# The depthwise convolution at the end of a four-layer kernel: its taps on four engines, one straight line of sixteen groups

### What is the reference?

```python
def _L3_conv_ref(x, kernel):
    mask = jnp.ones((n, n, 1), dtype=kernel.dtype).at[n // 2, n // 2, 0].set(0.0)
    k = kernel * mask
    k_hwio = k[:, :, None, :]
    out = jax.lax.conv_general_dilated(x, k_hwio, window_strides=(1, 1), padding='SAME', dimension_numbers=('NHWC', 'HWIO', 'NHWC'), feature_group_count=ch)
    return out + x
```

### What does the change do?

The eight taps are shared out anew. The two taps straight above and below (dx = 1) become diagonal matrices, and TensorE multiplies the image by them while it transposes the sum back; the list DIAG is made from all taps with dx = 1 other than the middle one, so it holds two. ScalarE multiplies (0, 0) and (0, 2). GpSimd adds those two products and the middle pixel into part. VectorE adds the other four taps to part. The reference's identity thus enters through GpSimd. The image has no padding columns (windows are cut to 63 columns instead), there is one image for each batch, and all sixteen groups stand in one program without loops, with four buffers for loads and three for part.

```diff
+    GROUPS_ALL = B * G
+    X_SLOTS = 4
+    TAPS = [(dy, dx) for dy in range(3) for dx in range(3) if (dy, dx) != (1, 1)]
+    DIAG = [(dy, dx) for dy, dx in TAPS if dx == 1]
+    PROD, SUMS = [(0, 0), (0, 2)], [(1, 0), (1, 2), (2, 0), (2, 2)]
+    PARTS = 3
+    NS, NPR, NPS = len(SUMS) * KC, len(PROD) * KC, len(PROD) * KC
...
-        image = sb("image", [P, KC, NP * NP])
-        x_in = [sb(f"x_in{k}", [P, 4, E]) for k in range(2)]
-        acc = [sb(f"acc{k}", [P, KC, BANK]) for k in range(2)]
-        prod = [sb(f"prod{k}", [P, 2, KC, BANK]) for k in range(2)]
+        diag = sb("diag", [P, KC, len(DIAG), P])
+        image = [sb(f"image{b}", [P, KC, NP * N]) for b in range(B)]
+        x_in = [sb(f"x_in{k}", [P, 4, E]) for k in range(X_SLOTS)]
+        prod = [sb(f"prod{k}", [P, len(PROD), KC, BANK]) for k in range(2)]
+        part = [sb(f"part{k}", [P, KC, BANK]) for k in range(PARTS)]
...
+        def window(g, k, dy, dx):
+            first = (g % G) * 8 + dy
+            return img[g // G][:, k, first:first + 8, max(dx - 1, 0):min(N + dx - 1, N)]
+        def rows(of, dx=1):
+            return of.rearrange("p (r c) -> p r c", c=N)[:, :, max(1 - dx, 0):min(N + 1 - dx, N)]
+        def rows_ready(g):
+            return (g + 1 if g % G == G - 1 else g + 2) * KC
...
+                def load(g):
+                    if g >= X_SLOTS:
+                        sp.wait_ge(xT_mm, g - X_SLOTS + 1)
+                    sp.dma_start(x_in[g % X_SLOTS][:, :, :], toks[g // G, g % G].rearrange("(t p) c -> p t c", p=P)
+                                 ).then_inc(x_loaded[g % X_SLOTS], 16)
+
+                for g in range(2):
+                    load(g)
                 for k in range(KC):
-                    sp.dma_start(tap[:, k, :], taps.rearrange("a b (k p) -> k p (a b)", p=P)[k], allow_slow_non_contiguous=True).then_inc(s["taps_in"], 16)
-                sp.wait_ge(s["taps_in"], 16 * KC + CREDIT)
+                    sp.dma_start(tap[:, k, :], taps.rearrange("a b (k p) -> k p (a b)", p=P)[k], allow_slow_non_contiguous=True).then_inc(taps_in, 16)
+                for g in range(2, X_SLOTS):
+                    load(g)
+                for g in range(GROUPS_ALL):
+                    if g + X_SLOTS < GROUPS_ALL:
+                        load(g + X_SLOTS)
+                    sp.wait_ge(back_copy, g + 1)
+                    sp.dma_start(out_toks[g // G, g % G].rearrange("(t p) c -> p t c", p=P), tile[g % 2][:, :, :]).then_inc(stored[g % 2], 16)
+                for k in range(2):
+                    sp.wait_ge(stored[k], GROUPS_ALL // 2 * 16)
...
+            @block.tensor
+            def _(pe):
+                def into_image(g):
+                    pe.wait_ge(x_loaded[g % X_SLOTS], (g // X_SLOTS + 1) * 16)
+                    if g >= 2:
+                        pe.wait_ge(image_copy, (g - 1) * KC)
+                    for k in range(KC):
+                        for t in range(4):
+                            mm = nc.tensor.transpose(psum[:, 2 * (g % 2) + k, t * P:t * P + P], x_in[g % X_SLOTS][:, t, k * P:k * P + P], eye)
+                    mm.then_inc(xT_mm, 1)
+                def back(g):
+                    if g >= 2:
+                        pe.wait_ge(back_copy, g - 1)
+                    if g == 0:
+                        pe.wait_ge(diag_made, KC * len(DIAG))
+                    pe.wait_ge(image_copy, rows_ready(g))
+                    pe.wait_ge(summed, (g + 1) * NS)
+                    for t in range(4):
+                        for k in range(KC):
+                            to = psum[:, 4 + 2 * (g % 2) + t // 2, (t % 2) * E + k * P:(t % 2) * E + k * P + P]
+                            nc.tensor.transpose(to, part[g % PARTS][:, k, t * P:t * P + P], eye)
+                            for q, (dy, dx) in enumerate(DIAG):
+                                first = (g % G) * 8 + 2 * t + dy
+                                mm = nc.tensor.matmul(to, image[g // G][:, k, first * N:first * N + P], diag[:, k, q, :],
+                                                      start=False, stop=(q == len(DIAG) - 1), skip_group_check=True)
+                    mm.then_inc(back_mm, 1)
+                for g in range(3):
+                    into_image(g)
+                for g in range(GROUPS_ALL):
+                    if g + 3 < GROUPS_ALL:
+                        into_image(g + 3)
+                    back(g)
+            @block.scalar
+            def _(act):
+                def into_image(g):
+                    act.wait_ge(xT_mm, g + 1)
+                    for k in range(KC):
+                        nc.scalar.activation(window(g, k, 1, 1), rows(psum[:, 2 * (g % 2) + k, :]), ACT.Copy).then_inc(image_copy, 1)
+                def multiply(g):
+                    act.wait_ge(image_copy, rows_ready(g))
+                    if g >= 2:
+                        act.wait_ge(parts, (g - 1) * NPS)
+                    for q, (dy, dx) in enumerate(PROD):
+                        for k in range(KC):
+                            nc.scalar.activation(rows(prod[g % 2][:, q, k, :], dx), window(g, k, dy, dx), ACT.Copy,
+                                                 scale=tap[:, k, dy * 3 + dx:dy * 3 + dx + 1]).then_inc(products, 1)
+                def send(g):
+                    act.wait_ge(back_mm, g + 1)
+                    if g >= 2:
+                        act.wait_ge(stored[g % 2], g // 2 * 16)
+                    nc.scalar.activation(tile[g % 2][:, :, :].rearrange("p t c -> p (t c)"),
+                                         psum[:, 4 + 2 * (g % 2):6 + 2 * (g % 2), :].rearrange("p a n -> p (a n)"), ACT.Copy
+                                         ).then_inc(back_copy, 1)
+                act.wait_ge(cleared, B * 2 + 2 * len(PROD))
+                for g in range(2):
+                    into_image(g)
+                act.wait_ge(taps_in, 16 * KC)
+                multiply(0)
+                into_image(2)
+                multiply(1)
+                for k in range(KC):
+                    for q, (dy, dx) in enumerate(DIAG):
+                        nc.scalar.activation(diag[:, k, q, :], eye, ACT.Copy, scale=tap[:, k, dy * 3 + dx:dy * 3 + dx + 1]
+                                             ).then_inc(diag_made, 1)
+                for g in range(GROUPS_ALL):
+                    if g + 3 < GROUPS_ALL:
+                        into_image(g + 3)
+                    if g + 2 < GROUPS_ALL:
+                        multiply(g + 2)
+                    if g >= 1:
+                        send(g - 1)
+                send(GROUPS_ALL - 1)
 
             @block.gpsimd
             def _(pool):
-                nc.gpsimd.memset(image[:, 0, :], 0.0).then_inc(s["cleared"], 1)
+                for g in range(GROUPS_ALL):
+                    for k in range(KC):
+                        pool.wait_ge(products, g * NPR + k + 1)
+                        if g >= PARTS:
+                            pool.wait_ge(back_mm, g - PARTS + 1)
+                        nc.gpsimd.tensor_tensor(rows(part[g % PARTS][:, k, :]), rows(prod[g % 2][:, 0, k, :]), window(g, k, 1, 1), ALU.add
+                                                ).then_inc(parts, 1)
+                    for k in range(KC):
+                        pool.wait_ge(products, g * NPR + KC + k + 1)
+                        pool.wait_ge(parts, g * NPS + k + 1)
+                        nc.gpsimd.tensor_tensor(part[g % PARTS][:, k, :], part[g % PARTS][:, k, :], prod[g % 2][:, 1, k, :], ALU.add
+                                                ).then_inc(parts, 1)
 
             @block.vector
             def _(dve):
-                nc.vector.memset(image[:, 1, :], 0.0).then_inc(s["cleared"], 1)
-                dve.wait_ge(s["cleared"], 2 + CREDIT)
...
-        PROD = TAPS[-2:]
-        SUMS = TAPS[:-2]
-        with nc.Fori(0, B) as b:
...
+                for im in img:
+                    for edge in (im[:, :, 0, :], im[:, :, NP - 1, :]):
+                        nc.vector.memset(edge, 0.0).then_inc(cleared, 1)
+                for p in prod:
+                    for q, (_dy, dx) in enumerate(PROD):
+                        nc.vector.memset(p[:, q, :, :].rearrange("p k (r c) -> p k r c", c=N)[:, :, :, 0 if dx == 0 else N - 1], 0.0
+                                         ).then_inc(cleared, 1)
+                dve.wait_ge(cleared, B * 2 + 2 * len(PROD))
+                dve.wait_ge(taps_in, 16 * KC)
+                for g in range(GROUPS_ALL):
+                    dve.wait_ge(image_copy, rows_ready(g))
+                    for a, (dy, dx) in enumerate(SUMS):
+                        for k in range(KC):
+                            if a:
+                                dve.wait_ge(summed, g * NS + (a - 1) * KC + k + 1)
+                            else:
+                                dve.wait_ge(parts, g * NPS + KC + k + 1)
+                            nc.vector.scalar_tensor_tensor(
```

(42 more changed lines are left out.)

### What does the profiler show before the change?

How to read it: one execution, slowest core, us unless ns; L and a number is a source line. 1 busy time by engine, 2 the same in 40 slices (tenths; PEclk the granted TensorE clock), 3 DMA queues, 4 the chain that set the end, 5 groups by cost and what they waited for, 6 DMA issues and landing times. The chain is left out here.

```text
span 4878.2 us, 211646 instructions
## 1 busy us (share of the span) xinstructions
PE 4541.5 (93%) x88144; PEld 3832.1 (79%) x88144; DVE 3454.6 (71%) x5697; ACT 2387.2 (49%) x6168; POOL 2174.4 (45%) x1145
## 2 busy tenths in 40 slices
PE   8899978999969999999899999998899979999967
PEld 7788867888846888888578888886788867788856
DVE  3799954899845666666656666663699953899966
ACT  4577744667623333333233333333577744677633
POOL 0799941999941000000310000000599960999920
PEclk9999999999989999999999999999999989999978
DMA  3000021000021000000200000002000012000012
GB/s 91 19 25 26 25 61 48 24 25 25 24 85 49 13 16 16 13 16 13 91 30 16 14 15 16 16 10 80 27 26 25 25 46 63 24 25 26 25 60 86
DMA packets 189072, 165.77 MB, mean 34 GB/s; under 512 B 26577, under 2 KB 183761, under 8 KB 188881
## 3 DMA queue, kind: packets, MB, share of 16 engines
q1 hardware_dynamic: 188880, 163.09, 11.2%
HBM read 112.69 MB, written 50.33 MB: 33 GB/s over the span
## 5 line engine op out<-in xcount | busy, mean ns | idle before, releaser
L844 POOL TENSOR_TENSOR tri_work<-tri_v,tri_work 128x1024 f32<-128x1024 f32 x768 | 1802.9, 2377 | 71.4 <-PE tri_psum L587 68.9
L763 DVE TENSOR_TENSOR tri_work<-tri_v,tri_psum 128x1024 f32<-128x1024 f32 x1280 | 1502.9, 1216 | 180.4 <-PE tri_psum L587 166.2
L587 PE MATMUL tri_psum<-tri_work 128*32 128x64 f32 x65536 | 1111.7, 221 | 47.5 <-issue 27.3
L587 PEld LDWEIGHTS tri_psum<-tri_work 128*32 128x32 f32 x65536 | 968.6, 110 | 207.6 <-issue 81.3
L1285 ACT ACTIVATE global_work<-global_psum 128x512 f32<-128x512 f32 x512 | 305.7, 597 | 996.0 <-PE global_psum L1244 996.0
L1263 PE MATMUL global_psum<-global_v_parts,global_pT_high 128*128 128x512 f32 x2048 | 767.4, 409 | 5.1 <-DVE global_pT_low L1344 4.6
L1363 POOL TENSOR_TENSOR global_work<-global_work,global_bp 128x256 f32<-128x256 f32 x64 | 45.9, 736 | 1569.5 <-DVE global_work L1320 1559.1
L1326 DVE TENSOR_REDUCE global_work<-global_work 128x1 f32<-128x512 f32 x512 | 349.5, 683 | 432.5 <-ACT global_work L1285 432.5
L1266 PE MATMUL global_psum<-global_v_parts,global_pT_low 128*128 128x256 f32 x2048 | 573.6, 280 | 0.0
L1263 PEld LDWEIGHTS global_psum<-global_v_parts,global_pT_high 128*128 128x128 f32 x2048 | 384.3, 188 | 97.0 <-DVE global_pT_low L1344 20.2
L1244 PE MATMUL global_psum<-global_k_high,global_q_high 128*128 128x512 f32 x1024 | 419.4, 410 | 15.4 <-DVE global_q_low L1303 12.6
(11 more groups left out here) (135 smaller groups left out, 6999.5 us busy)
## 6 DMA issues: line engine op xcount, KB each, us to landing
tri_work<-in_x SPq DMA_DIRECT2D x192, 128.0 KB, 2.0
tri_work<-x SPq DMA_DIRECT2D x192, 128.0 KB, 2.0
x<-tri_work SPq DMA_DIRECT2D x128, 128.0 KB, 1.7
tri_work<-in_x SPq DMA_DIRECT2D x128, 64.0 KB, 2.2
global_work<-x SPq DMA_DIRECT2D x16, 512.0 KB, 4.5
xn<-global_work SPq DMA_DIRECT2D x16, 512.0 KB, 5.0
qT<-global_work SPq DMA_DIRECT2D x32, 256.0 KB, 2.1
global_work<-qT SPq DMA_DIRECT2D x64, 128.0 KB, 2.2
```

The source lines that it names most:

```text
L587: mm = nc.tensor.matmul(psum[32 * g:32 * g + 32, OW, to:to + N], v1_diag[:, at_diag:at_diag + 32], src[:, at_ * N:at_ * N + N], start=(u = ...
L763: nc.vector.tensor_tensor(prod_d[k % 2].rearrange("p (d j) -> p d j", d=CU), v2[:, c:c + CU, :], psum[:, A[n.slot], head * N:(head + 1) * ...
L844: nc.gpsimd.tensor_tensor(prod_p[k % 2].rearrange("p (d j) -> p d j", d=CU), v2[:, c:c + CU, :], a_sb[n.slot][:, h * N:(h + 1) * N].unsque ...
```

### How long did it take before?

| what | value |
|---|---|
| time, median of 3 runs | 4877.38 us (4875.4 to 4878.2) |
| profiled execution, its own time | 4879.9 us |
| its span in the trace | 4878.2 us |
| mean granted TensorE clock | 0.967 |
| busy, TensorE / VectorE / ScalarE / GpSimd | 93% / 71% / 49% / 45% of the span |
| convolution: first DMA issue to the end | 4693.62 to 4878.2 us |
| its first transpose | 4702.98 us |

### Faster or slower?

Change in run time: +0.18%.

The kernel after took 4886.19 us (median of 17 runs, 4879.36 to 4895.26) against 4877.27 us before (17 runs): a ratio of 1.0018, 95% interval 1.0011 to 1.0026. It became slower by about 9 us.

A forecast was written before the change was run, and what follows sets the result against it. TensorE was to bound the convolution: 16 x 7.1 = 114 us, plus 20 filling, 3 first group at half clock, 8 last store: 145 us, 40 less than now; 8 kept back, 32 gained: 4845 us, range 4832 to 4866.

The forecast's parts named there:

- TensorE becomes the limit: In the convolution: TensorE at 7.1 us a group, more than VectorE's 5.9, so sixteen groups take 114 us.
- allowed 8 us for it: Kept back from the 40 us gain for stalls, from a ring spanning three groups, and for drops of the clock.
- not the limit: GpSimd's four additions a group in the convolution: about 1.2 us each, 4.8 us a group.
- the ring of three groups: In the convolution, from transposing through ScalarE, GpSimd and VectorE to TensorE: nearly 7 us a group.
- the forecast's sum for VectorE: In the convolution, four of twelve multiply-adds leave VectorE: 16 x 8 x 0.74 = 95 us remain.
- 16 + 24 x 2 = 64 records: TensorE's records for a convolution group after the change, up from 56; at 111 ns each, 7.1 us.
- Twelve times 743 ns: VectorE's pace in the convolution before the change: 8.9 us a group, 143 us for sixteen groups.
- The way to end slower: Waiting TensorE stays at half clock: 14.2 us a group, sixteen 227 us, kernel about 4945 us; chance of slower 0.05.
- the refill between the batches: VectorE stands still about 18 us between the convolution's batches while the pipeline drains and refills; the change removes it.

### Why was the prediction wrong?

The forecast was 4845 us, 32 us faster, on the view that TensorE becomes the limit with 7.1 us a group. The kernel became 9 us slower.

**The main cause: a ring of one group.** The forecast saw a ring "from transposing through ScalarE, GpSimd and VectorE to TensorE" that spans three groups and allowed 8 us for it. It overlooked a shorter one that the change itself closed, by letting ScalarE copy the image three groups ahead instead of two. A load is issued behind the store of an earlier group; that store waits for ScalarE's copy out of PSUM; and on ScalarE this copy stands behind the image copy that needs the load before. One turn (load 4.7 us, transposes 2.0, image copy 1.1, products 2.5, copy out 0.9, issues 0.4) took 11.8 us and let one group pass, against the 7.1 us of the forecast and about 8.8 us in the steady part of the kernel before (68 multiply-adds, twelve a group, from 4725 to 4775 us). Ten such turns are 46 us more than ten groups at 7.1 us; the whole miss is 41 us. Issuing the store three places later, and nothing else, brought the kernel from a ratio of 1.0018 to 0.9960, 4857.97 us; giving ScalarE the copy out first, and nothing else, to 0.9967, 4861.08 us. Either cut is worth 25 to 28 us, and the load no longer waits for the group just before it.

**The second limit: GpSimd and VectorE do not add side by side at their own speeds.** The forecast priced a multiply-add at 0.74 us with VectorE alone on the data, and an addition at 1.2 us, "not the limit". While both worked, a multiply-add took 1.73 us and an addition up to 1.70 us. In the turns of the short ring they seldom met (842 ns on average, 4730 to 4840 us), so this was hidden. With the short ring cut, the limit was the ring of three groups that the forecast had seen, but at 9.5 us a group and not "nearly 7": of its 28 us for three groups, eight multiply-adds took 13.3 us, where eight alone take 5.4. Reducing GpSimd's additions to an eighth as well, the rest of the sums left out, took the kernel to 4811.28 us (ratio 0.9861); with memsets in the place of the other seven eighths it took 4815.31 us (0.9883) and the multiply-adds stayed at 0.76 us. By the ratios some 38 us hang on the two slowing each other and 10 us more, not clear of noise, on the length of GpSimd's work; with the short ring in place the small additions gained only 8 to 10 us in all.

The Trainium skill, on the page "SBUF — State Buffer", section "Who interferes with whom", says that a VectorE instruction with two SBUF inputs contends with a GpSimd instruction that reads SBUF, and not with one that only writes it. The runs agree: 1.73 us beside additions, 0.76 us beside memsets. By that rule the forecast's sum for VectorE could not stand wherever both work at once, since every multiply-add of the change reads the image and part, and every addition reads products and the image or part.

**TensorE's count was too high.** "16 + 24 x 2 = 64 records" took three products for each of the eight blocks of a group; there are two taps, so it is 16 + 16 x 2 = 48 (the trace has 512 records of products, 32 a group). At 111 ns that is 5.3 us, not 7.1. The error made the forecast time longer and so partly hid how far off its waits were: by its own prices VectorE, at 5.9 us, was the limit, and the sum would have been about 19 us shorter. With the ring cut and most of GpSimd's sums left out the kernel ran at 5.4 us a group.

**VectorE's pace before was right by luck.** Twelve times 743 ns gave 8.9 us a group, and 8.8 us was measured. But 743 ns is how long one multiply-add lasts; they follow each other every 0.67 us (107.3 us for 160), so twelve take 8.0 us, and the rest was waiting: VectorE was busy 44.77 of 50 us (4725 to 4775 us).

**The way to end slower had the right sign for the wrong reason.** The forecast's one way to lose, at 4945 us, had TensorE as the limit at half clock. TensorE did have a granted clock of 0.80 on average (4730 to 4840 us), but it was busy only 71.9 of these 110 us and waited for loads; what the clock adds to a turn of the ring is, by an estimate, 0.9 us, the transposes of 1.98 instead of 1.04 us.

**What held:** the refill between the batches is gone, VectorE has a third fewer multiply-adds, and with the two limits gone the kernel is 67 us under the one before (4811.28 against 4878.43 us). That kernel leaves out most of GpSimd's sums, so how much of the 67 us a kernel that does all the work could keep, beyond the 17 to 20 us that either reordering brings, is not shown.

### What carries over to other kernels?

When a change deepens the look-ahead, follow each transfer back through its issuing queue: what stands in front of it there, which engine ends that wait, and what that engine does first. If the answer comes back to the transfer before, the buffers beyond one do not help, and the ring passes one tile a turn. Before work is moved to GpSimd, ask what VectorE reads at the same time: take its price from a row where both read, or plan for the two taking turns; and when one limit is removed and the gain is half of what it should be, look for the next beneath it.

### What did the runs show of the hardware?

VectorE and GpSimd, each with two inputs in SBUF, fell into step: 1729 ns for a multiply-add of 128 x 504 and 1527 to 1700 ns for an addition of 128 x 512 in the same stretch (4787 to 4799 us with the store issued later). Alone a multiply-add lasts about 0.74 us and the next follows after 0.67 us, and an addition takes 1.25 us. The pair together got one of each through in about 1.7 us, little less than one after the other (1.9 us). Memsets on GpSimd (737 ns for 128 x 768) left the multiply-adds at 757 ns.

TensorE's granted clock was low after its waits: with the store issued later it was busy 0.03 us from 4762.0 to 4772.4 us; the clock was then 0.50 from 4772.4 to 4774.5 us and, as it went on working, 1.00 from 4775.6 to 4778.4 us. Eight transposes took 1.98 us at 0.50 and 1.04 us at 1.00.
